# The last normalisation of a fused attention and expert block: root by ScalarE, last product in two halves, bias product on 128 rows

### What is the reference?

```python
def _layernorm(x, axis=-1, eps=1e-05):
    m = jnp.mean(x, axis=axis, keepdims=True)
    v = jnp.var(x, axis=axis, keepdims=True)
    return (x - m) / jnp.sqrt(v + eps)

def _moe(h, w_gate, we1, be1, we2, be2):          # E = 4 experts, 2 of them per token
    ...
    raw = jax.nn.softmax(x @ w_gate, axis=-1)
    top_vals, top_idx = jax.lax.top_k(raw, TOP_K)
    w = jax.nn.softmax(top_vals, axis=-1)
    comb = jnp.zeros((t, E), x.dtype).at[jnp.arange(t)[:, None], top_idx].add(w)
    hmid = jax.nn.gelu(jnp.einsum('td,edi->tei', x, we1) + be1[None], approximate=False)
    eout = jnp.einsum('tei,eid->ted', hmid, we2) + be2[None]
    out = jnp.einsum('te,ted->td', comb, eout)
    ...

x = _layernorm(x + _L0_attn_ref(x, ...))          # attention with a window, 16 heads of 16
# _L0_ffn_ref(x) = h + _moe(_layernorm(h) * w + b), h = x + attention of 16 heads of 128
x = _layernorm(x + _L0_ffn_ref(x, ...))
```

### Which lines change?

Three things change for tile 1. Its last expert's second product is made in two halves of 128 columns in two PSUM banks; VectorE adds each half and takes its statistics. The two sets of statistics are aggregated, ScalarE takes the square root of 4(variance + eps), and VectorE makes its reciprocal u and one correcting step, y = (3 - 4(variance + eps) u^2) u, ahead of the final step. The operands of the bias product have 128 rows in place of 4, the added ones zero: GpSimd zeroes those of `comb`, and the transfer of `be2` brings the others.

```diff
-        down_with = [[2, 2, 4, 4], [2, 2, 3, 4]]
+        last_down = [o_bank, qk_bank]
+        down_with = [[2, 2, 4, 4], [2, 2, 3]]
...
-        be2_rows, comb_rows = stage[3][0:E, 0:C], stage[4][0:E, 0:P]
+        be2_rows, comb_rows = stage[3][:, 0:C], stage[4][:, 0:P]
+        last_stats, last_root = sb("last_stats", [P, 2, 6]), sb("last_root", [P, 5])
...
+                pool.memset(comb_rows, 0.0).then_inc(comb_zeroed, 1)
+                pool.memset(last_root[:, 4:5], 4.0 * EPS).then_inc(eps_done, 1)
                 add_x(1)
...
+                act.wait_ge(comb_zeroed, 1)
                 act.wait_ge(comb_psum, 1)
-                act.activation(comb_rows, y_bank[0][0:E, 0:P], ACT.Copy).then_inc(comb_done, 1)
+                act.activation(comb_rows[0:E, :], y_bank[0][0:E, 0:P], ACT.Copy).then_inc(comb_done, 1)
+                act.activation(warm[:, 1:2], warm[:, 0:1], ACT.Sqrt)
+                act.wait_ge(eps_done, 1)
+                act.wait_ge(last_ln, 3)
+                act.activation(last_root[:, 0:1], ln["o", 1][1][:, 1:2], ACT.Sqrt, bias=last_root[:, 4:5], scale=4.0)\
+                   .then_inc(last_sqrt, 1)
...
+                def mix_last(half):
+
+                    dve.wait_ge(half_down, half + 1)
+                    dve.wait_ge(bias_added, 1)
+                    part = slice(half * P, half * P + P)
+                    dve.scalar_tensor_tensor(out=mix[:, 1, part], in0=last_down[half][:, 0:P], scalar=comb[:, 1, E - 1:E],
+                                             in1=mix[:, 1, part], op0=ALU.mult, op1=ALU.add).then_inc(half_mixed, 1)
+                    dve.wait_ge(half_mixed, half + 1)
+                    dve.bn_stats(last_stats[:, half, :], mix[:, 1, part]).then_inc(last_ln, 1)
+
+                def layernorm_last():
+
+
+                    mv, (u, neg, w, y) = ln["o", 1][1], (last_root[:, i:i + 1] for i in range(4))
+                    dve.wait_ge(last_ln, 2)
+                    dve.bn_aggr(mv, last_stats[:, :, :]).then_inc(last_ln, 1)
+                    dve.wait_ge(last_ln, 3)
+                    dve.tensor_scalar(neg, mv[:, 1:2], -4.0, -4.0 * EPS, ALU.mult, ALU.add).then_inc(last_ln, 1)
+                    dve.wait_ge(last_sqrt, 1)
+                    dve.reciprocal(u, u).then_inc(last_ln, 1)
+                    dve.wait_ge(last_ln, 5)
+                    dve.tensor_scalar(w, u, u, neg, ALU.mult, ALU.mult).then_inc(last_ln, 1)
+                    dve.wait_ge(last_ln, 6)
+                    dve.tensor_scalar(y, w, 3.0, u, ALU.add, ALU.mult).then_inc(last_ln, 1)
+                    dve.wait_ge(last_ln, 7)
+                    dve.tensor_scalar(mix[:, 1, :], mix[:, 1, :], mv[:, 0:1], y, ALU.subtract, ALU.mult).then_inc(last_ln, 1)
...
-                for e in range(E):
-                    if e == E - 1:
-                        add_biases()
+                for e in range(E - 1):
                     mix_expert(1, e)
-                for n in range(LN_COUNT):
-                    layernorm_o(1, n)
+                add_biases()
+                for half in range(2):
+                    mix_last(half)
+                layernorm_last()
...
+                    if tile and e == E - 1:
+                        for half in range(2):
+                            for c in range(KC):
+                                ins = pe.matmul(last_down[half][:, 0:P], units[:, e, c, :],
+                                                w_down[:, e, c, half * P:half * P + P], start=(c == 0), stop=(c == KC - 1),
+                                                skip_group_check=True)
+                            ins.then_inc(half_down, 1)
+                        return
...
-        "be2": f["be2"].reshape(E, C),
+        "be2": np.concatenate([f["be2"].reshape(E, C), np.zeros((P - E, C))]).astype(np.float32),
```

More of the change, by code:

```diff
@@ L112 @@
 LN_COUNT, LNX_COUNT = 10, 8
+LNO_COUNT = 8
 N_ROUTE, R_SHIFTED, R_GAP = 15, 1, 12
@@ L267, in build @@
         down_at = [[(y_bank[0], 0), (y_bank[0], C), (y_bank[1], 0), (y_bank[1], C)],
-                   [(s_bank[0], 0), (s_bank[0], C), (s_bank[1], 0), (o_bank, 0)]]
-        down_with = [[2, 2, 4, 4], [2, 2, 3, 4]]
+                   [(s_bank[0], 0), (s_bank[0], C), (s_bank[1], 0)]]
+        last_down = [o_bank, qk_bank]
+        down_with = [[2, 2, 4, 4], [2, 2, 3]]
         (k_in, q_in, masks_in, ident_in, x_in, wo_a_in, consts_in, cols_in, rows_in, moe_in, be2_in) = (sem(n) for n in (
@@ L299, in build @@
                              "stored", "dve_passed"))
-        be2_rows, comb_rows = stage[3][0:E, 0:C], stage[4][0:E, 0:P]
+        comb_zeroed, eps_done, half_down, half_mixed, last_ln, last_sqrt = (
+            sem(n) for n in ("comb_zeroed", "eps_done", "half_down", "half_mixed", "last_ln", "last_sqrt"))
+        be2_rows, comb_rows = stage[3][:, 0:C], stage[4][:, 0:P]
+        last_stats, last_root = sb("last_stats", [P, 2, 6]), sb("last_root", [P, 5])
         x_view = x.rearrange("(t p) c -> p t c", p=P)
@@ L390, in _ @@
                 for tile in range(TT):
-                    sp.wait_ge(ln_done["o"], LN_COUNT * (tile + 1))
+                    if tile:
+                        sp.wait_ge(last_ln, LNO_COUNT)
+                    else:
+                        sp.wait_ge(ln_done["o"], LN_COUNT)
                     sp.dma_start(out_view[:, tile, :], mix[:, tile, :]).then_inc(stored, 16)
@@ L827, in mix_expert @@
                         dve.wait_ge(mixed, tile * E + e)
-                        if tile and e == E - 1:
-                            dve.wait_ge(bias_added, 1)
                     else:
```

### Where does the old version spend its time?

How to read it: one execution, slowest core, us unless ns; L and a number is a source line. 1 busy time by engine, 2 the same in 40 slices (tenths; PEclk the granted TensorE clock), 3 DMA queues, 4 the chain that set the end, 5 groups by cost and what they waited for, 6 DMA issues and landing times.

```text
span 145.3 us, 2968 instructions; the slowest of 8 cores (144.0 to 145.3 us)
## 1 busy us (share of the span) xinstructions
PE 133.9 (92%) x925; PEld 105.4 (73%) x925; DVE 95.8 (66%) x379; ACT 84.9 (58%) x251; POOL 76.7 (53%) x96
## 2 busy tenths in 40 slices
PE   5798999999999999998999998999999998999930
PEld 3285754443689999988899987778889887979710
DVE  1041993116764676989889898776986377688773
ACT  4049167874697212657556569866675477886400
POOL 3019999345798975898977976234533133010000
PEclk9999999999999888899999999999999999999996
DMA  4989899922466710000000000993000000000101
GB/s 103 221 259 302 179 230 332 338 92 72 145 144 184 197 60 0 5 0 0 2 5 0 2 0 11 281 320 153 0 7 0 0 0 5 2 0 0 36 7 36
DMA packets 6776, 13.55 MB, mean 93 GB/s; under 512 B 868, under 2 KB 1768, under 8 KB 6504
## 3 DMA queue, kind: packets, MB, share of 16 engines
q1 hardware_dynamic: 6328, 12.96, 30.4%
q10 hardware_dynamic: 432, 0.39, 1.1%
HBM read 13.09 MB, written 0.26 MB: 92 GB/s over the span
## 4 chain that ended last, share of the span: by engine, by line
PE 78%; DVE 6%; DMA 6%; ACT 3%; issue 3%; SPq 1%; POOL 0%; DVEq 0%; ACTq 0%
PE s_bank L1111 9%; DMA stage<-w_b_dram 6%; PE t_bank L1122 5%; PE qk_bank L118 4%; PE o_bank L1141 3%; PE y_bank L118 3%; PE y_bank L120 3%; PE y_bank L119 3%; PE qk_bank L119 3%; PE qk_bank L120 3%; PE v_bank L118 3%; PE v_bank L120 3%; PE v_bank L119 3%; PE v_bank L1019 3%; PE y_bank L1141 3%
## 5 line engine op out<-in xcount | busy, mean ns | idle before, releaser
L399 POOL TENSOR_TENSOR w_lo<-stage,w_hi 128x512 fp32r<-128x512 f32 x24 | 30.1, 1281 | 17.3 <-ACT w_hi L455 17.2
L526 ACT ACTIVATE pt_b<-t_bank 128x128 f32<-128x128 f32 (+1 forms) x32 | 10.5, 328 | 18.5 <-PE t_bank L1122 18.4
L413 POOL TENSOR_TENSOR arena<-arena,rows_b 128x256 f32<-128x256 f32 x16 | 9.9, 618 | 20.1 <-DVE rows_b L735 20.1
L503 ACT ACTIVATE arena<-arena,rows_b 128x128 f32<-128x128 f32 (+1 forms) x32 | 14.5, 454 | 6.2 <-DVE rows_b L729 6.0
L712 DVE SCALAR_TENSOR_TENSOR qk_ring<-qk_bank,cols,consts 128x256 f32<-128x256 f32 x32 | 13.3, 476 | 5.1 <-PE qk_bank L120 5.1
L424 POOL TENSOR_TENSOR rot<-qk_ring 128x384 f32<-128x384 f32 x16 | 16.2, 1010 | 0.0
L723 DVE CUSTOM_DVE_ANT_0 arena<-s_bank,consts 128x128 f32<-128x128 f32 (+1 forms) x32 | 11.3, 354 | 6.4 <-PE s_bank L1111 3.2
L406 POOL TENSOR_TENSOR w_lo<-stage,w_hi 128x256 fp32r<-128x256 f32 x16 | 11.7, 733 | 6.8 <-ACT w_hi L462 6.8
L455 ACT ACTIVATE w_hi<-stage 128x512 fp32r<-128x512 f32 x24 | 13.9, 627 | 1.7 <-DMA stage<-w_b_dram 1.6
L712 DVE SCALAR_TENSOR_TENSOR qk_ring<-v_bank,cols,consts 128x256 f32<-128x256 f32 x32 | 13.2, 476 | 0.0
L1122 PE MATMUL t_bank<-consts,arena 128*128 128x128 f32 x48 | 11.6, 295 | 1.1 <-ACT arena L510 0.5
(11 more groups left out here) (263 smaller groups left out, 391.1 us busy)
## 6 DMA issues: line engine op xcount, KB each, us to landing
stage<-w_b_dram SPq DMA_DIRECT2D x32, 256.0 KB, 4.5
arena<-w_moe_dram SPq DMA_DIRECT2D x2, 1024.0 KB, 10.9
qk_ring<-rows_dram SPq DMA_DIRECT2D x1, 640.0 KB, 5.9
consts<-consts_dram SPq DMA_DIRECT2D x1, 456.0 KB, 7.3
arena<-xt_dram SPq DMA_DIRECT2D x1, 256.0 KB, 4.1
arena<-w_a_dram SPq DMA_DIRECT2D x1, 256.0 KB, 6.2
xs<-x_dram SPq DMA_DIRECT2D x1, 256.0 KB, 6.3
arena<-w_out_a_dram SPq DMA_DIRECT2D x1, 256.0 KB, 6.5
```

What stands on the lines that cost most here:

```text
L399: pool.tensor_tensor(w_lo[:, region(c)], stage[c % NSTAGE][:, :], w_hi[:, region(c)].bitcast(F32), ALU.subtract).then_inc(w_lo_done, 1)
L503: act.activation(probs_b[:, i, 0:n], probs_b[:, i, 0:n], ACT.Exp, bias=neg_max_b[:, i:i + 1], scale=SCALE_B, accum_out=row_sum_b[:, i:i + ...
```

### How fast was the old version?

| | |
|---|---|
| median of 3 runs | 146.82 us (146.62 to 147.06) |
| time of the profiled execution | 147.09 us |
| its span, slowest core (core 7) | 145.3 us (all cores 144.0 to 145.3) |
| busy: PE, DVE, ACT, POOL | 133.9, 95.8, 84.9, 76.7 us |
| TensorE's mean granted clock on core 7 | 0.971 of full speed |
| chain that ended last | PE 78%, DVE 6%, DMA 6%, ACT 3% of the span |

### Did it help?

The edit saved 0.69% of the run time.

The changed kernel takes 146.12 us (median of 14 runs, 145.87 to 146.64) against 147.08 us of the kernel before in the same comparison (14 runs, 146.62 to 148.06): ratio 0.9931, 95% interval 0.9916 to 0.9947. It is faster by 0.7%, about 1 us.

What follows compares the result with a forecast made beforehand. The prediction took the kernel's end as a serial path where nothing overlaps, with VectorE's own chain limiting the halves. Root 0.7 us and pause 0.1 us were entered as 146.82 - 0.75 = 146.05 us, between 145.5 and 146.6 us.

Steps and rivals of the forecast that it cites:

- the main cause: Last normalisation: the gain is in the root, moved to ScalarE; halves and padding are worth about nothing.
- The root's term: Last normalisation: seven dependent one-column steps, 1.74 us to the final multiplication, become about 1.0 us, saving 0.7 us.
- The other steps: After ScalarE's root: a reciprocal of about 0.15 us and two steps of 0.27 and 0.21 us.
- The pause's term: Between statistics and aggregation: the 0.14 us pause shrinks by 0.1 us, because no counter instruction stands between.
- The halves and the padding together: Last expert sum: TensorE's 0.47 us wait goes, but four VectorE instructions end near 140.5 us as now; worth about nothing.
- the fixed part: Short VectorE instructions: 0.15 us for one column, the basis for estimating the halves' additions and statistics.
- A second table load: At ScalarE's root: loading the table again would put 1.28 us on the path, making the time about 147.3 us.

### Why was the prediction right, and where a term was off?

The forecast was 146.05 us between 145.5 and 146.6 us, 0.75 us faster; measured were 146.12 us and a ratio of 0.9931 (0.9916 to 0.9947), a gain of about 1 us. The direction and the main cause hold. That the time came within 0.1 us is in part luck: two terms of the sum were mis-sized in opposite directions, and the gain, forecast too small, was taken from 146.82 us for the kernel before, which took 147.08 us in the comparison.

**The main cause is the root on ScalarE.** With the old root put back alone in the changed kernel, the stretch from the start of the three expert sums to the start of the final step is 5.57 us; with the new one it is 4.98 us (5.88 us before). So 0.59 of the 0.90 us are the root's: a root on ScalarE, a reciprocal and one correcting step in place of an integer guess and two rounds of correction on VectorE. Put alone into the kernel before, it took 0.77 us off the same stretch (ratio 0.9946, 0.9904 to 0.9989), because there it also bridges a pause of 0.20 us on VectorE: ScalarE starts 0.09 us after the aggregation, while VectorE's small step still starts 0.20 us after it.

**The root's term was a little too large.** Seven steps of 1.74 us in all were to become about 1.0 us, saving 0.7 us. Measured from the first small step to the final step were 1.15 us, a saving of 0.59 us. The miss is mostly ScalarE's instruction: it was taken as 0.20 us from one without a bias column, and it took 0.29 us; it starts 0.10 us after the aggregation ends. The other steps took what was forecast (0.16, 0.27 and 0.21 us). The Trainium skill, "ScalarE: Activation LUTs", section "What ACT_TABLE_LOAD costs", says that each pointer operand adds about 93 ns to such an instruction; the trace agrees, with 294 ns for the root and 203 to 204 ns for those without a bias column.

**The pause's term was too small.** It was to bring 0.1 us, from VectorE's gap of 0.14 us ahead of the aggregation. Between the statistics and the aggregation stands an instruction that only raises a counter, for which nothing waits. Dropped alone from the kernel before, it took 0.27 us off the stretch: the gap ahead fell to 0.03 us, and the 0.20 us behind the aggregation to 0.04 us. All five kernels measured without it show gaps of 0.03 to 0.04 us in both places. The changed kernel drops that instruction too, so 0.27 us of its gain stand beside the root's 0.59 us. The prediction's sum began at the first small step and did not name the second pause. Its two terms also make 0.8 us, while its last sum takes off 0.75 us.

**The halves and the padding together were worth about nothing, as forecast; the padding alone was not.** The change also makes the last expert's product in two halves, and pads the bias product from 4 rows to 128 so that TensorE is done earlier. The trace has all four combinations, from the start of the sums to the end of the statistics: neither 3.61 us, halves alone (with the new root) 3.55 us, padding alone 3.27 us, both 3.55 us. With the padding alone VectorE's gap before the last addition fell from 0.47 to 0.14 us, and the stretch to the final step was 0.34 us shorter in the trace; the timed ratio, 1.0001 within 0.9963 to 1.0039, could not resolve it. With the new root as well, the product whole made the stretch 4.64 us, 0.34 us shorter than the 4.98 us with halves. With halves, the bias product on 4 rows or on 128 made no difference: 4.98 us both times. So the halves hide TensorE's lateness, but VectorE pays for it with two more instructions about as much as they hide; the padding removes the lateness without that price. Whoever does both pays VectorE's extra instructions for nothing. For those the prediction said 0.35 us an addition and 0.30 us a set of statistics; they took 0.35 and 0.33 us, and 0.29 us. (Half the columns on top of the 0.15 us that it named as the fixed part would make 0.32 and 0.29 us.) That the padding alone could be worth 0.34 us was not said.

**A second table load did not happen.** The prediction feared that ScalarE would load its table once more at the root itself, 1.28 us on the path. ScalarE loads its table at 137.12 us for 1.28 us, and the root comes at 140.56 us without another load. The Trainium skill, "ScalarE: Activation LUTs", section "What ACT_TABLE_LOAD costs", has a switch of tables cost about 2.66 us with a drain. The trace differs here: the next instruction starts at 138.42 us, 0.02 us after the load ends, and no drain shows behind it.

**What stays open** is why dropping the counter instruction also ends the pause *behind* the aggregation. The three kernels that have it in the last normalisation show both pauses, the five without it neither. Yet in the kernel before, another normalisation with the same counter shows only the pause ahead (statistics at 126.76 us for 0.43 us, aggregation at 127.34 us for 0.18 us, next step at 127.55 us). So the counter alone does not make the second pause, and something else at this place in the program takes part; no run shows what.

### What carries over to other kernels?

On a tail where one instruction waits for the other, count instructions and hand-overs as well as columns: each small VectorE step cost 0.19 to 0.31 us from start to start, a trip to ScalarE and back for a root 0.43 us from the aggregation's end to the reciprocal's start, and a counter that nobody read 0.27 us here, of which 0.11 us lay ahead of the aggregation and the rest in a pause whose cause is open. Splitting work into halves pays only while the consumer would otherwise wait for the producer; look at the consumer's gap first, and if the producer can be made early enough by another step, leave the work whole. Judge two remedies for one wait apart and together, since their gains need not add: up to the end of the statistics, halves alone took 0.06 us off, padding alone 0.34 us, and both 0.06 us.

### What did the hardware show that was not expected?

The gap ahead of a dependent VectorE instruction goes with the number of waits ahead of it. With one wait the gap is 0.03 to 0.04 us (statistics after the addition, the small steps). With two it is 0.10 to 0.11 us: the half's addition at 138.96 us, after the bias addition that ended at 138.86 us, waits for both its product and the addition. In the kernel with the 128-row bias product alone three waits stand there, and the gap is 0.14 us (137.33 + 0.42 = 137.75 us to 137.89 us). No run changed the number of waits alone, and those with two or three also wait for TensorE, so this is a pattern and no shown cause.

Independent VectorE instructions overlap: the second half's addition starts at 139.56 us, while the first half's statistics run from 139.35 to 139.64 us. The Trainium skill, "VectorE: DVE Perf Modes", section "The DRAIN you can't avoid", has the next operation wait until the pipeline is empty and adds that one that is not held starts earlier; here it starts 0.08 us earlier, and 0.04 us later when it depends on the result.

TensorE's weight loads pause for 0.33 us ahead of weights on 4 rows and again ahead of the 128-row weights behind them. With all operands on 128 rows neither pause is there, and with the halves in place TensorE's last product then ends 2.26 us after the start of the sums in place of 2.65 us.
